# Embedding tower on one core: ids spread by TensorE, a split product stage with two buffers

**Trace summary.** How to read it: one execution, slowest core, us unless ns; L and a number is a source line. 1 busy time by engine, 2 the same in 40 slices (tenths; PEclk the granted TensorE clock), 3 DMA queues, 4 the chain that set the end, 5 groups by cost and what they waited for, 6 DMA issues and landing times.

```text
span 131.9 us, 3645 instructions
## 1 busy us (share of the span) xinstructions
PE 102.8 (78%) x1516; PEld 89.5 (68%) x1516; DVE 65.7 (50%) x160; ACT 71.6 (54%) x163; POOL 80.7 (61%) x80
## 2 busy tenths in 40 slices
PE   4989999204999997349998858999655999447991
PEld 4857777104788886339996738997545999447981
DVE  1499999970039910895030796021599011791000
ACT  3495669820138793899121799213599323792222
POOL 2498898887788887777778778778777720000000
PEclk9999999955589999997799985699995599955999
DMA  3999999982121102212213212113122110000000
GB/s 67 315 409 396 384 388 288 356 295 62 46 60 42 40 22 63 60 46 60 67 40 84 58 48 60 47 52 79 52 60 63 41 40 6 21 5 0 5 0 1
DMA packets 7539, 13.94 MB, mean 106 GB/s; under 512 B 2364, under 2 KB 3428, under 8 KB 7524
## 3 DMA queue, kind: packets, MB, share of 16 engines
q1 hardware_dynamic: 5076, 8.73, 19.4%
q0 software_dynamic: 2304, 4.72, 13.3%
q10 hardware_dynamic: 144, 0.26, 0.8%
HBM read 13.71 MB, written 0.00 MB: 104 GB/s over the span
## 4 chain that ended last, share of the span: by engine, by line
POOL 53%; PE 18%; issue 15%; DMA 7%; DVE 4%; POOLq 1%; ACT 1%; DVEq 0%
POOL rows L248 53%; PE hid L425 11%; DMA rows<-tbl,idx 4%; DVE zt L185 3%; PE ps L434 3%; DMA idx<-ids 3%; PE tp L408 2%; PE gram L416 1%; POOLq L71 1%; DVE zt L177 1%; ACT h L322 0%; PE ps L443 0%; DVEq L71 0%; ACT y_sb L256 0%; POOLq L245 0%
## 5 line engine op out<-in xcount | busy, mean ns | idle before, releaser
L248 POOL DMA_INDIRECT rows<-tbl,idx x72 | 79.8, 1108 | 24.8 <-issue 21.3
L425 PE MATMUL hid<-zt,w_sb 128*128 128x128 f32 x192 | 30.6, 328 | 5.2 <-DVE zt L185 5.2
L395 PE MATMUL hid<-hot,part 128*128 128x512 f32 x128 | 33.5, 420 | 0.8 <-ACT part L256 0.8
L425 PEld LDWEIGHTS hid<-zt,w_sb 128*128 128x128 f32 x192 | 29.5, 242 | 5.9 <-issue 5.9
L395 PEld LDWEIGHTS hid<-hot,part 128*128 128x128 f32 x128 | 24.9, 201 | 7.8 <-ACT part L256 1.1
L256 ACT ACTIVATE zt<-gram 26x96 f32<-26x96 f32 (+1 forms) x80 | 24.5, 307 | 10.2 <-PE gram L416 9.2
L349 DVE TENSOR_SCALAR hot<-ids_all,row_no 128x512 fp32r<-128x512 int32 x56 | 22.9, 480 | 13.9 <-PE hid L395 9.7
L416 PE MATMUL gram<-xt 128*29 128x26 f32 x1024 | 15.8, 194 | 7.6 <-issue 5.8
L185 DVE COPY zt<-gram 26x96 f32<-26x96 f32 x64 | 21.0, 328 | 1.0
L408 PE MATMUL tp<-ident,rows 128*128 128x128 f32 x72 | 12.1, 301 | 11.0 <-DMA rows<-tbl,idx 10.9
L416 PEld LDWEIGHTS gram<-xt 128*29 128x29 f32 x1024 | 12.7, 107 | 11.0 <-issue 9.9
(11 more groups left out here) (19 smaller groups left out, 29.2 us busy)
## 6 DMA issues: line engine op xcount, KB each, us to landing
tbl<-picked_tables SPq DMA_DIRECT2D x8, 512.0 KB, 8.1
ids_all<-picked_ids SPq DMA_DIRECT2D x7, 256.0 KB, 8.1
w_sb<-w SPq DMA_DIRECT2D x6, 256.0 KB, 7.6
rows<-tbl,idx POOLq DMA_INDIRECT x72, 2.5
w_sb<-w SPq DMA_DIRECT2D x1, 512.0 KB, 11.0
ids_all<-picked_ids ACTq DMA_DIRECT2D x1, 256.0 KB, 4.4
found<-x_t SPq DMA_DIRECT2D x1, 256.0 KB, 14.3
zt<-x_t SPq DMA_DIRECT2D x12, 18.0 KB
```

The lines of the kernel that those rows point to most:

```text
L248: pool.indirect_dma_start(rows[:, t % 2, p - AHEAD, :], None, tables[f][:, :], bass.IndirectOffsetOnAxis(ap=idx[:, t, f:f + 1], axis=0),). ...
L395: last = pe.matmul(lookup_bank(k), part[:, i, n, c, :], hot[:, i, c, :], start=n == 0 and c == 0, stop=n == PARTS - 1 and c == ROWS_EACH - 1)
L425: last = pe.matmul(chunk(c), w1_sb[:, j, c * P:(c + 1) * P], zt[:, j, :], start=j == 0, stop=j == STEPS - 1)
```

**Starting point.**

| | us |
|---|---|
| median of three runs (lowest, highest) | 133.66 (132.52, 133.91) |
| the profiled execution, its own time | 133.75 |
| its span in the profile | 131.9 |
| TensorE busy, matmuls | 102.8 (78%) |
| GpSimd busy | 80.7 (61%) |
| ScalarE busy | 71.6 (54%) |
| VectorE busy | 65.7 (50%) |
| VectorE's low parts of the tables (8, 1.215 us each) | 9.7 |
| VectorE's first compare starts at | 5.26 |
| TensorE's waits for gathered rows, four | 10.9 |
| last gather starts at | 105.29 |
| chain that ended last: GpSimd's gathers | 53% of the span |
| the same chain: TensorE | 18% |
| the same chain: "issue" (no wait that the profile shows) | 15% |

**Task.**

```python
e = jnp.stack([tbl_0[ids[:, 0]], ..., tbl_25[ids[:, 25]]], axis=1)
combined = jnp.concatenate([e, r_dense_x[:, None, :]], axis=1)
z = jnp.einsum('bfd,bgd->bfg', combined, combined)[:, _TRIU_I, _TRIU_J]
h = jnp.concatenate([z, r_dense_x], axis=1)          # 512 x 479
h = jnp.maximum(h @ W_top1 + b_top1, 0.0)            # 479 -> 512
h = jnp.maximum(h @ W_top2 + b_top2, 0.0)            # 512 -> 256
y = h @ W_top3                                       # 256 -> 1
```

**Modification.** The picked ids are no longer broadcast to 128 partitions by DMA, but loaded as 8 rows, converted to float, and spread by a matmul with a selection matrix into PSUM: one spread for VectorE's compares and one for ScalarE's steps, which now make one or two of a table's eight one-hot rows. The low part of a table is made in four pieces instead of one. `xt` and `gram` have two buffers and `zt` a place for every tile. The pairs are laid out so that layer 1 takes five steps instead of six: three from the columns of `xt` that are there early, two from the late ones, which for the last tile are multiplied apart. Products run in eight pieces of 16 matmuls, in the first two tiles with an idle 128-column matmul between pieces, later with layers of the tile before. Layer 2 puts the samples on the partitions, its bias is a matmul, and layer 3 is one VectorE operation with an accumulated sum. Loops over tiles are unrolled. The dense rows of `zt` are loaded once for all tiles.

```diff
...
+BY_ACT = [2, 1, 2, 1, 2, 1, 2, 1]
+BY_DVE = [ROWS_EACH - n for n in BY_ACT]
+SQUARES = [sum(BY_ACT[:k]) for k in range(K + 1)]
...
-NB = len(BLOCKS)
-FIRST = ([("lookup", k) for k in range(3)]
-         + [("block", 0), ("lookup", 3), ("block", 1), ("block", 2), ("lookup", 4), ("block", 3)]
-         + [("lookup", k) for k in range(5, K - 1)] + [("block", k) for k in range(4, NB)] + [("lookup", K - 1)])
...
+STEPS, EARLY = 5, 3
+LATE = STEPS - EARLY
+EARLY_COLS = VECS - GROUP * STEPS
+LATE_COLS = EARLY_COLS + GROUP * EARLY
...
+def height(q, early):
+    return DUPS + (EARLY_COLS + EARLY * (q + 1) - 1 if early else LATE_COLS + LATE * (q + 1) - 1)
...
+SPARES = [(0, height(0, True), 17, 3), (1, height(1, True), 14, 3), (2, height(2, True), 11, 3), (3, height(3, True), 1, 2)]
+BLOCKS = [[9, 10], [11, 12, 13, 14], [15, 16, 17, 18], [19, 20, 21, 22], [23, 24, 25, 26]]
+NB = len(BLOCKS)
+TP = 2
+FIRST = [("lookup", 0), ("block", 0, 0), ("lookup", 1), ("block", 0, 1), ("lookup", 2), ("block", 0, 2),
+         ("lookup", 3), ("block", 0, 3), ("lookup", 4), ("block", 0, 4), ("lookup", 5), ("lookup", 6),
+         ("block", 1, 0), ("block", 1, 1), ("lookup", 7), ("block", 1, 2), ("block", 1, 3)]
+LAST = TILES - 1
+EARLY_BLOCKS = 3
+REST = (LAST + 1) % 2
+EARLY_ROWS = height(GROUP - 1, True)
 WARM = 10
-TP = 3
 N1, N2 = 512, 256
...
         ident = sb("ident", [P, P])
...
+        def gram_bank(i, half):
+            n = GROUPS // 2
+            return gram[:, i, n * half:n * (half + 1), :].rearrange("p g v -> p (g v)")
+        def dve_ids(k):
+            return gram_bank(0, k % 2)
+        act_ids = gram_bank(1, 0)
+        ps2 = hid[:, 0, 2:4, :].rearrange("p a b -> p (a b)")
...
+        def z_early(copy, t, samples):
             for q in range(GROUP):
-                if q == HOME:
-                    eng.wait_ge(low_done, FILLS * t + (f + 1))
+                n, v = height(q, True), EARLY_COLS - 1 + EARLY * q
                 for s in samples:
                     last = copy(
...
+        def z_late(copy, t, samples, i, g0, g1):
+            for q in range(GROUP):
+                n, v = height(q, False), LATE_COLS - 1 + LATE * q
+                for s in samples:
+                    last = copy(
+                        zt[QUAD * q:QUAD * q + n, EARLY:STEPS, t, QUAD * s + g0:QUAD * s + g1],
+                        mine(s, n, i, g0, g1, v, v + LATE))
...
+        def z_copies(eng, copy, t, samples, main_done, done, between=None):
+            eng.wait_ge(s_gram, t + 1)
+            z_early(copy, t, samples).then_inc(main_done, 1)
+            if between:
+                between()
+            if t < LAST:
+                z_late(copy, t, samples, t % 2, 0, GROUPS)
+            eng.wait_ge(main_done, t + 1)
+            z_lows(copy, t, samples).then_inc(done, 1)
...
+        def z_rest(eng, copy, samples, done):
+            for f in range(2):
+                eng.wait_ge(s_gram, TILES + f + 1)
+                z_late(copy, LAST, samples, REST, GROUPS // 2 * f, GROUPS // 2 * (f + 1)).then_inc(done, 1)
...
-                high_part(k)
-            for what, k in FIRST:
-                if what == "block":
-                    xt_block(act, copy, 0, k)
+            last_one_hots(0)
+            high_part(0)
+            high_part(1)
+            last_one_hots(1)
...
-                if k == K - 2:
-                    act.wait_ge(s_found, K - 1)
-                    act.wait_ge(s_dense, 16)
-                    copy(xt[:, :, VECS:LOW_ROWS].rearrange("d b k -> d k b"), found[:, 0:LOW, 0:P])
-                    copy(xt[:, :, 0:K].rearrange("d b k -> d k b"), found[:, 0:K, 0:P])
...
+            z_copies(act, copy, 1, (0, 1), s_main_a, s_za, lambda: relus(0, (0, 1)))
+            relus(0, (2, 3))
+            xt_block(act, copy, 2, 1)
+            ahead(2, 0, K).then_inc(s_xp, 1)
+            ahead(3, 0, K).then_inc(s_xp, 1)
+            xt_block(act, copy, 2, 3)
+            relus(1, range(C1))
+            z_copies(act, copy, 2, (0, 1), s_main_a, s_za)
+            xt_block(act, copy, 3, 1)
+            relus(2, range(C1))
+            z_copies(act, copy, LAST, (0, 1), s_main_a, s_za)
+            xt_block(act, copy, LAST, 3)
...
+            def table(k):
+                dve.wait_ge(s_spread_v, k + 1)
                 if k >= 2:
                     dve.wait_ge(s_look, k - 1)
-                for c in range(BY_DVE):
-                    made = dve.tensor_scalar(hot[:, k % 2, c, :], ids_all[:, k, :],
-                                             row_no[:, c:c + 1], None, ALU.is_equal)
-                    if c in (HALF - 1, BY_DVE - 1):
+                n = 0
+                for c in range(BY_DVE[k]):
+                    made = dve.tensor_scalar(hot[:, k % 2, c, :], dve_ids(k), row_no[:, c:c + 1], None, ALU.is_equal)
+                    if c in (HALF - 1, BY_DVE[k] - 1):
                         made.then_inc(s_hot, 1)
...
+            def results(t):
+                dve.wait_ge(s_l2, t + 1)
+                dve.scalar_tensor_tensor(h2[:, :], ps2, 0.0, w3_sb[:, :], ALU.max, ALU.mult,
+                                         accum_out=y_sb[:, t:t + 1]).then_inc(s_y, 1)
...
+            xt_block(dve, dve.tensor_copy, 1, 0)
+            xt_block(dve, dve.tensor_copy, 1, 2)
+            xt_block(dve, dve.tensor_copy, 1, 4)
+            z_copies(dve, dve.tensor_copy, 0, (2, 3), s_main_v, s_zv)
+            xt_block(dve, dve.tensor_copy, 2, 0)
+            z_copies(dve, dve.tensor_copy, 1, (2, 3), s_main_v, s_zv)
+            xt_block(dve, dve.tensor_copy, 2, 2)
+            results(0)
+            xt_block(dve, dve.tensor_copy, 2, 4)
+            z_copies(dve, dve.tensor_copy, 2, (2, 3), s_main_v, s_zv, lambda: results(1))
+            xt_block(dve, dve.tensor_copy, 3, 0)
+            xt_block(dve, dve.tensor_copy, 3, 2)
...
+            def spread_for_dve(k):
+                if k >= 2:
+                    pe.wait_ge(s_hot, 2 * (k - 1))
+                pe.matmul(dve_ids(k), pick[:, k, :], ids_r[:, :], start=True, stop=True).then_inc(s_spread_v, 1)
+            def spread_for_act(k):
+                if k >= 1:
+                    pe.wait_ge(s_off, SQUARES[k])
+                pe.matmul(act_ids, pick[:, k, :], ids_r[:, :], start=True, stop=True).then_inc(s_spread_a, 1)
...
+            def products(t, i, groups, rows_used, vectors):
+                v0, v1 = vectors
+                for g in groups:
                     for s in range(GROUP):
-                        b = (f * FILL + g) * GROUP + s
-                        last = pe.matmul(
-                            gram[QUAD * s:QUAD * s + LOW_ROWS, f, g * COLS:(g + 1) * COLS],
-                            xt[:, b, 0:LOW_ROWS], xt[:, b, 1:VECS], start=True, stop=True,
-                            tile_position=(0, QUAD * s))
...
+            def layer1(t, c, steps):
+                for j in steps:
+                    last = pe.matmul(chunk(c), w1_sb[:, j, P * c:P * (c + 1)], zt[:, j, t, :],
+                                     start=j == 0 and (t < LAST or c < 2), stop=j == STEPS - 1, skip_group_check=True)
+                if steps[-1] == STEPS - 1:
+                    last.then_inc(s_l1, 1)
...
+            def bias2(t):
+                pe.wait_ge(s_h1, C1 * t + 3)
+                pe.matmul(ps2, ones[0:1, :], b2_sb[:, :], start=True, stop=False, skip_group_check=True)
...
+            def stay_warm():
+                pe.matmul(hid[:, 0, 2, :], ident[:, :], ident[:, :], start=True, stop=True, skip_group_check=True)
...
+            spread_for_dve(0)
+            spread_for_act(0)
+            spread_for_dve(1)
+            for step in FIRST:
+                if step[0] == "block":
+                    transposes(*step[1:])
+                    continue
+                k = step[1]
+                if k + 1 < K:
+                    spread_for_act(k + 1)
+                lookup(k)
+                if k + 2 < K:
+                    spread_for_dve(k + 2)
...
             pe.wait_ge(s_found, K - 1)
-            open_products(0)
+            for n in range(PIECES):
+                last = whole(0, n)
+                if n < PIECES - 1:
+                    stay_warm()
+            last.then_inc(s_gram, 1)
+            transposes(1, 4)
+            ready_for_products(1, range(NB))
+            for n in range(PIECES):
+                last = whole(1, n)
+                if n < PIECES - 1:
+                    stay_warm()
+            last.then_inc(s_gram, 1)
+            transposes(2, 0)
...
-                layers(t, (transposes(t + 1, k, True) for k in range(NB)))
-                open_products(t + 1)
-                layer3(t)
-            layers(TILES - 1, ())
-            layer3(TILES - 1)
-def pair_rows():
+            z_done(1)
+            layer1_all(0, every)
+            transposes(2, 2)
+            layer2_all(0)
+            transposes(2, 3)
+            z_done(2)
+            pe.wait_ge(s_y, 1)
+            layer1(1, 0, every)
```

(185 more changed lines are left out.)

289 lines of the change are left out of this document (132 added, 157 removed).

**Outcome.** Slower: a run takes 3.1% more time than it did.

The changed kernel took 137.61 us (135.89 to 140.88) against 133.78 us of the kernel before: 1.031 times as long, 95% interval 1.023 to 1.040. The profiled execution has a span of 136.0 us, against 131.9 us.

A forecast was written before the change was run, and what follows sets the result against it. Lookups, limited by VectorE, end near 50 us as before, then tiles follow one another; the 131.9 us span less 12 (9 over three spacings, 3 of gather waits) gives about 120, so 121.5 us, 8 times in 10 between 113 and 130.

The forecast's parts named there:

- 2 us of idle matmuls: Products of the tiles: idle matmuls were counted as 2 us against the savings from buffers, shorter layer 1 and ready gathers.
- The lookups end near 50 us, as before: Lookups: VectorE becomes the limit, 52 compares about 34 us, low parts some 11 us, start 5 us; end near 50 us.
- Gathers go at full pace if VectorE's reads of SBUF slowed them: Lookups: gathers 0.94 us busy, 1.25 us apart, last issued near 95 instead of 105.29 us; slower compares eat the gain.
- 3 us a tile, 9 us over three: Tile spacings of 18.6 us: each shortens by 3 us through buffers, five-step layer 1 (1.4 us a tile) and ready gathers.
- ScalarE's copies of looked-up columns: Ahead of tile 2: these copies, now with duplicates, stand against the tiles' savings; no separate size given.
- The forecast's slower case: Lookups stretch to 58 us, ScalarE's queue holds spacing at 19 us, time 136 us; chance of slower 0.07.

**Why the prediction was wrong.**

The forecast was 121.5 us, faster; the kernel takes 137.61 us, 1.031 times the time before. The main cause: the change holds a gain, but its 14 idle matmuls, whose results nothing reads, and VectorE's compares from PSUM cost more than the gain. With the idle matmuls out and one ScalarE copy moved, the kernel took 0.995 of the time before; with six compares per table on VectorE, instead of six or seven by turns, 0.955; with only the idle matmuls put back into that, 1.022.

- **"2 us of idle matmuls."** This term failed most. The chain of the changed kernel shows 7 at 0.42 us and, where the granted clock was 0.50 (64 to 73 us), 7 at 0.73 us: 8.0 us. In two kernels that differ by them alone and start their products together, tile 1's products ended at 70.9 us with them and 64.4 us without. Nor did they hold the clock: with them it fell to 0.62 between 60 and 70 us. Without them it was 1.00 in that pair, but 0.54 in another kernel, so no effect on the clock is shown either way. Without them TensorE had gaps of 1.0 and 1.5 us inside the products, which is less.
- **"The lookups end near 50 us, as before."** VectorE was rightly named as the limit, and a compare came every 0.66 us against 0.65 forecast. The sum was short at its ends: compares start at 6.6 us, not 5, so that the compares and the low parts (each table less its rounded high part, also VectorE's) end at 51.5 us (6.6 + 52 x 0.66 + 32 x 0.33), and behind the last compare come 3.0 us of the last table's matmuls and 0.9 us of transposes. Products started at 55.0 us instead of 50.6. The kernel before with this id path alone took 1.034 of its time; with one compare per table moved from VectorE to ScalarE, 0.976; with only the matmuls that spread the ids added, unread, 0.972. So the compares cost; the spreads fill time in which TensorE waited for rows.
- **"Gathers go at full pace if VectorE's reads of SBUF slowed them."** Right: 0.94 us each beside the compares from PSUM, 1.28 us beside those from SBUF before. With ids in SBUF again, 20 of the changed kernel's 72 gathers took 1.1 to 2.1 us. The Trainium skill, SBUF — State Buffer, section "SBUF: two separate sides", says that VectorE's two-port operations on SBUF keep GpSimd from writing the descriptors of its DMAs; the traces agree in what they show of the compares, the slow gathers, though no row shows the port or whether a compare is such an operation. The low parts hold gathers too: with the new id path alone, where a low part is one operation of 1.2 us, a gather that starts beside it takes 1.70 us. The last gather started at 93.0 us, forecast 95; 2.0 us come from an earlier first gather (2.85 us instead of 4.80), which the forecast did not have. It was also right that the compares eat this gain.
- **"3 us a tile, 9 us over three."** Its terms were there. Layer 1 kept TensorE busy for 22.6 us instead of 30.6, 2.0 us a tile for 1.4 forecast (a sixth of 8.3 us; the two halves of layer 1 were 7.2 us, not twice the first), and its waits for copies into zt fell from 5.2 to 2.9 us. Tile 3's products start 53.8 us after tile 0's, 60.6 before: 6.8 us saved in spite of the idle matmuls. What took it back had no term in the forecast: the last tile, from its first products to the end, takes 27.3 us instead of 20.7. Layer 2 of the tile before, 4.3 us, now runs among its products, and its late products wait 3.2 us for VectorE's copy of the last block. No run tried to shorten it.
- **ScalarE's copies of looked-up columns** for tiles 2 and 3, 7.2 us in a row, were named and given no price of their own. They and the idle matmuls held the same start, that of tile 2's products at 89.2 us: with the idle matmuls out alone it was 87.4 us, with the copy moved as well 83.2, and the time fell to 0.995 of the kernel before.
- **The forecast's slower case**, lookups to 58 us and tiles at 19 us for 136 us, had the right time, the first half of the mechanism and the wrong second half: products started at 55.0 us, the tiles came 17.9 us apart, and the last tile made up the rest. That its time was right is partly luck; 7 in 100 was too little for a sum that left ScalarE's queue and the last tile without a price.

**What to carry to other kernels.**

Price a filler by what it takes in the chain, at the lower clock too; then look for gaps that it would have to close. Moving an operand to PSUM to free GpSimd's gathers pays only if VectorE, slower there, is not the next limit: here one compare of eight given to ScalarE decided between 1.034 and 0.976. Where two engines hold the same start, one edit shows little: take both away before calling a part worthless. Work that moves out of the spacing of the tiles can come back behind the last one: add up to the end of the kernel.

**What was not expected.**

Sixteen matmuls that nothing reads, put among the lookups of the kernel before, made it faster, 0.972 (0.962 to 0.981). Its trace shows gathers that start 1.9 us and end 4.4 us earlier, with a small load of the ids ahead of a large one; which of the edit's two parts made the gain no run tells. Layer 1 between the pieces of tile 1's products, real work in place of a filler, was slower (0.991 of the kernel before) than layer 1 behind them (0.967), though more than half of the distance in the traces began ahead of the edit.
